# Output stage of a three-layer decoder kernel: TensorE adds the residual of five units into the PSUM bank of their tanh

**Profiler page.** The page is one execution under the profiler, slowest core; times in us unless marked ns, Lnnn a source line. Parts: engine busy times, 40 slices in busy tenths (PEclk is TensorE's granted clock), DMA queues, the critical chain, the costliest instruction groups (busy, mean ns, idle before and its releaser), DMA issues.

```text
span 525.8 us, 17929 instructions
## 1 busy us (share of the span) xinstructions
PE 499.2 (95%) x6139; PEld 441.6 (84%) x6139; DVE 449.4 (85%) x1851; ACT 440.4 (84%) x1392; POOL 323.4 (62%) x586
## 2 busy tenths in 40 slices
PE   7999999999999999999999999999999999988990
PEld 5677899999999999999999999999888889766780
DVE  3579899999999999999998999999988989864797
ACT  4777889999999999999999999998989888654597
POOL 0345667666666666666666766666666656771386
PEclk9999999999999999999999999999999999999995
DMA  5011111111111111011111011111101111100034
GB/s 200 12 54 48 42 42 33 32 42 40 40 40 40 40 40 40 23 37 40 40 40 37 26 37 40 50 30 51 41 7 48 34 41 32 33 1 2 18 144 160
DMA packets 21643, 23.60 MB, mean 45 GB/s; under 512 B 2401, under 2 KB 19426, under 8 KB 21474
## 3 DMA queue, kind: packets, MB, share of 16 engines
q1 hardware_dynamic: 21602, 23.08, 14.1%
HBM read 18.88 MB, written 4.19 MB: 44 GB/s over the span
## 4 chain that ended last, share of the span: by engine, by line
PE 77%; DVE 10%; ACT 7%; issue 3%; POOL 2%; DMA 1%; SPq 0%; POOLq 0%; DVEq 0%
PE gate_banks L415 8%; PE bank L408 8%; PE bank L409 7%; PE bank L410 7%; PE banks L531 5%; PE banks L541 4%; PE gate_banks L738 4%; PE bank L422 3%; PE banks L657 3%; PE bank L593 3%; PE bank L585 3%; PE bank L578 3%; PE banks L665 2%; PE bank L673 2%; ACT x_all L1944 2%
## 5 line engine op out<-in xcount | busy, mean ns | idle before, releaser
L415 PE MATMUL gate_banks<-state,gate_u 128*64 128x64 f32 x1536 | 69.6, 225 | 2.4 <-DVE state L2106 1.2
L415 PEld LDWEIGHTS gate_banks<-state,gate_u 128*64 128x64 f32 x1536 | 57.2, 137 | 11.2 <-DVE state L2106 2.7
L408 PE MATMUL bank<-sw_hi,x_lo 128*128 128x512 f32 x128 | 57.3, 448 | 1.1 <-POOL x_lo L2921 0.7
L409 PE MATMUL bank<-sw_lo,x_hi 128*128 128x512 f32 x128 | 51.4, 402 | 0.0
L410 PE MATMUL bank<-sw_hi,x_hi 128*128 128x512 f32 x128 | 51.3, 401 | 0.0
L1333 ACT ACTIVATE hidden<-bank,b_beta 128x256 f32<-128x256 f32 x64 | 27.0, 475 | 12.0 <-PE bank L410 11.8
L2976 POOL TENSOR_TENSOR x_lo<-x2T_all,x_hi 128x256 fp32r<-128x256 f32 x32 | 23.7, 741 | 21.3 <-ACT x_hi L1327 21.3
L2921 POOL TENSOR_TENSOR x_lo<-xT,x_hi 128x256 fp32r<-128x256 f32 x32 | 23.5, 736 | 19.5 <-ACT x_hi L1359 19.5
L2948 POOL TENSOR_TENSOR ve<-mv,ln_eps 128x2 f32<-128x2 f32 x32 | 6.3, 197 | 46.0 <-DVE mv L1982 46.0
L531 PE MATMUL banks<-wts,hidden 128*64 128x128 f32 x512 | 33.7, 274 | 0.0
L2965 POOL TENSOR_TENSOR x_lo<-x1T,x_hi 128x256 fp32r<-128x256 f32 x32 | 23.4, 730 | 16.5 <-ACT x_hi L1482 13.7
(11 more groups left out here) (229 smaller groups left out, 1950.2 us busy)
## 6 DMA issues: line engine op xcount, KB each, us to landing
xT<-x_cols SPq DMA_DIRECT2D x32, 128.0 KB, 2.1
x_mlp<-x_rows SPq DMA_DIRECT2D x32, 128.0 KB, 2.0
x_attn<-x_rows SPq DMA_DIRECT2D x32, 128.0 KB, 2.1
ctxT<-ctx_cols SPq DMA_DIRECT2D x32, 128.0 KB, 2.0
out<-x_all SPq DMA_DIRECT2D x14, 256.0 KB, 2.0
wts<-weights SPq DMA_DIRECT2D x1, 1285.0 KB, 7.5
out<-x_all SPq DMA_DIRECT2D x4, 128.0 KB, 1.7
con<-consts SPq DMA_DIRECT2D x1, 320.0 KB, 4.8
```

What stands on the lines that cost most here:

```text
L408: pe.matmul(dst, lhs_lo, rhs_hi, start=start, stop=False, skip_group_check=not start)
L409: pe.matmul(dst, lhs_hi, rhs_lo, start=False, stop=False, skip_group_check=not start)
L415: mm = pe.matmul(gate(g, k)[half, :], gate_u[:, g, half], state[:], start=False, stop=True, skip_group_check=True)
```

**Starting point.**

- time, median of 3 (lowest, highest): 527.1 us (526.62, 528.04)
- profiled execution, its own time: 527.58 us
- its span in the trace: 525.8 us
- busy share of the span: PE, DVE, ACT, POOL: 95%, 85%, 84%, 62%
- busy in 500 to 505 us: PE, DVE, ACT, POOL: 5.00, 5.00, 5.00, 4.39 us
- busy in 505 to 510 us: PE, DVE, ACT, POOL: 5.00, 5.00, 5.00, 4.38 us
- busy in 515 to 520 us: PE, DVE, ACT, POOL: 0.00, 4.92, 5.00, 4.16 us
- granted TensorE clock, 495 to 510 us / 515 to 520 us: 1.00 / 0.50

**Reference program.**

```python
def _L0_ffn_ref(x, wf, uf, bf, wi, ui, bi, wc, uc, bc, wo, uo, bo, in_c):
    def step(c, xt):
        ft = jax.nn.sigmoid(xt @ wf.T + c @ uf.T + bf)
        it = jax.nn.sigmoid(xt @ wi.T + c @ ui.T + bi)
        gt = jnp.tanh(xt @ wc.T + c @ uc.T + bc)
        return (ft * c + it * gt, None)
    c_final, _ = lax.scan(step, c0, x)
    return jnp.tanh(jnp.einsum('tbi,oi->tbo', x, wo) + c_final @ uo.T + bo)

x = _layernorm(x + attention_and_mlp(x))
x = _layernorm(x + retention(x, ctx))
x = _layernorm(x + _L0_ffn_ref(x, ...))       # the output stage is the end of this line
```

**Modification.** ON_PE names units 4, 6, 8, 10 and 12. For these TensorE adds x2 to the tanh in the bank, with one matmul for each tile (x2T_all as the stationary operand, the identity as the moving one, accumulating on the bank), issued ahead of the matmuls of the unit three later. VectorE's residual of these units is left out; their bn_stats and ScalarE's scaling read the bank instead of x2_all, and the scaling writes x2_all as before. A bank of such a unit is released by ScalarE's scaling (f_oa) instead of VectorE's residual (f_s). VectorE takes the statistics of such a unit one iteration later, ahead of the next unit's residual.

```diff
+ON_PE = [4, 6, 8, 10, 12]
...
+            by_act = lambda n: sum(1 for m, u in zip(ON_DVE[:n + 1], UNITS) if m < u[1])
+            by_dve = lambda n: sum(1 for m in range(n + 1) if m not in ON_PE)
...
+            def add_x2(n):
+
+                t0, k = UNITS[n]
+                pe.wait_ge(f_tanh, n + 1)
+                for t in range(k):
+                    mm = pe.matmul(OUT_Z[n % 6][:, t * D:(t + 1) * D], x2T_all[:, (t0 + t) * P:(t0 + t + 1) * P], ident,
+                                   start=False, stop=True, skip_group_check=True)
+                mm.then_inc(f_add_mm, 1)
+
             for n in range(5, len(UNITS)):
-                if n >= 6:
-                    pe.wait_ge(f_s, n - 5)
+                if n - 3 in ON_PE:
+                    add_x2(n - 3)
+                if n - 6 in ON_PE:
+                    pe.wait_ge(f_oa, by_act(n - 6))
+                elif n >= 6:
+                    pe.wait_ge(f_s, by_dve(n - 6))
                 tokens(n)
                 state_part(n)
...
                 for t in range(t0 + ON_DVE[n], t0 + k):
-                    ins = act.activation(tile(t), tile(t), ACT.Identity, bias=e_nb[:, t:t + 1], scale=e_rs[:, t:t + 1])
+                    summed = OUT_Z[n % 6][:, (t - t0) * D:(t - t0 + 1) * D] if n in ON_PE else tile(t)
+                    ins = act.activation(tile(t), summed, ACT.Identity, bias=e_nb[:, t:t + 1], scale=e_rs[:, t:t + 1])
                 ins.then_inc(f_oa, 1)
...
             def summed(n):
 
                 t0, k = UNITS[n]
-                dve.wait_ge(f_s, n + 1)
+                if n in ON_PE:
+                    dve.wait_ge(f_add_mm, 2 + ON_PE.index(n))
+                else:
+                    dve.wait_ge(f_s, by_dve(n))
                 for t in range(t0, t0 + k):
-                    ins = dve.bn_stats(e_st[:, t, :], tile(t))
+                    of = OUT_Z[n % 6][:, (t - t0) * D:(t - t0 + 1) * D] if n in ON_PE else tile(t)
+                    ins = dve.bn_stats(e_st[:, t, :], of)
                 ins.then_inc(f_st, 1)
...
             for n in range(len(UNITS)):
-                residual(n)
+                if n - 1 in ON_PE:
+                    summed(n - 1)
+                if n not in ON_PE:
+                    residual(n)
                 if n == 1:
                     sum_high()
                 if n >= 1:
                     moments(n - 1)
                 if n >= 3:
                     scaled(n - 3)
-                summed(n)
+                if n not in ON_PE:
+                    summed(n)
```

**Outcome.** About level: a run takes 0.35% more time than it did.

The changed kernel took 528.82 us (528.35 to 529.37, 7 runs) against 526.88 us (526.32 to 528.04, 7 runs) before: a ratio of 1.0035 (95% interval 1.0026 to 1.0044), slower by about 1.9 us. Forecast were 526.9 us and a range that ended at 528.6.

The account below looks back on a forecast made before the run. The prediction took ScalarE's tanh and scaling to set the pace where the change acts. Minus 0.7 us from PSUM reads plus 0.5 us of stalls gave about -0.2 from 527.1: 526.9 us, range 525.6 to 528.6.

Parts of the forecast that it names:

- That is work beside the pace setter, so I count it as nothing: Output stage, VectorE: removing five 0.67 us residuals, 3.4 us in all, counts as no gain because ScalarE sets the pace.
- The tail behind unit 13 is as before: End of the output stage: the work behind unit 13 stays unchanged, with no term in the sum.
- The addition ends late, its chain to the scaling is about in balance, and ScalarE's stalls come to 0.3 to 0.6 us: Units added by TensorE: 5.8 us from bank release to bias, 5.7 us ScalarE cover; stalls add 0.3 to 0.6 us.
- ScalarE gains 0.03 to 0.04 us for each of twenty scalings that read PSUM: Output stage, ScalarE: twenty scalings reading PSUM instead of SBUF take 0.6 to 0.8 us off the pace.
- The other side that the prediction named: Output stage: chain late by 0.4 us at all five units, no PSUM gain, 529.1 us; slower given 0.19.

**Why the prediction was wrong.**

The main cause of the loss is where TensorE makes the additions in its own order: behind the matmuls of another unit. In each of the five units VectorE has to wait for a sum that comes 2.1 us or more after the tanh, and its five waits, 3.65 us in all, exceed the 2.95 us of residuals that it was spared. With the additions issued one place earlier in TensorE's order, and nothing else altered, the kernel took 526.68 us instead of 528.82, against 527.04 before.

**"That is work beside the pace setter, so I count it as nothing": this step failed.** The prediction took VectorE as a follower of ScalarE, put nothing into the sum for the residuals removed, and put no price on VectorE's waits for the additions. But VectorE had hardly any slack before. Here are its residuals of units 7, 8 and 9 in the kernel before, with its other work between them and no idle time that the profile shows:

```profile
502.52 0.67 DVE L2842 TENSOR_TENSOR x_all<-x_all,bank 128x512 f32<-128x512 f32 x1
...
504.16 0.67 DVE L2842 TENSOR_TENSOR x_all<-x_all,banks 128x512 f32<-128x512 f32 x1
...
506.05 0.67 DVE L2842 TENSOR_TENSOR x_all<-x_all,banks 128x512 f32<-128x512 f32 x1
```

This pair of units cost it 3.53 us of the 3.71 us that ScalarE needed. VectorE's account from the residual of unit 3 to that of unit 14, in steps from start to start, after against before:

- five residuals less, 0.59 us each: minus 2.95 us;
- from the start of the scaling ahead of the five statistics to the start of these, 5.23 us instead of 1.15: plus 4.08 us, of which 3.65 us are the idle time (the rest is that the next instruction otherwise starts before the scaling has ended);
- statistics on the bank, 0.81 us a unit instead of 0.78: plus 0.14 us;
- moments (bn_aggr) that now directly follow the statistics that they need, 0.88 us behind their start where the next step used to come after 0.76: plus 0.58 us;
- short waits of the residuals of units 10, 12 and 14 for their tanh, which only the kernel before had: minus 0.39 us.

That is plus 1.46 us; measured from the first tanh of the stage, the residual of unit 14 starts 1.44 us later. The five waits did not cost alike. From the first tanh, the residual that follows the statistics of unit 4, 6, 8, 10 and 12 started 0.72, 0.80, 1.29, 1.32 and 1.62 us later than before. The waits of 1.07, 0.85 and 0.85 us (units 4, 8, 12) pushed VectorE back; those of 0.43 and 0.45 us (units 6 and 10) hardly did, as they are shorter than the residual that was saved.

**"The tail behind unit 13 is as before": right in its length, wrong in where it starts.** The tail is the work from unit 14 on. From the residual of unit 14 to the last scaling the kernel took 8.40 us before and 8.50 after. The prediction tied that start to ScalarE's tanh. The tanh and the residual of unit 14 after the change:

```profile
514.33 0.61 ACT L1949 ACTIVATE banks<-banks 128x512 f32<-128x512 f32 x1
...
515.89 0.67 DVE L2862 TENSOR_TENSOR x_all<-x_all,banks 128x512 f32<-128x512 f32 x1
```

and the tanh before, which VectorE followed at 515.17 us:

```profile
514.56 0.57 ACT L1932 ACTIVATE banks<-banks 128x512 f32<-128x512 f32 x1
```

The tanh came only 0.44 us later (measured from the scaling of unit 2: 16.42 us before, 16.86 after). But VectorE, pushed back by its waits, reached the residual 0.95 us after the tanh had ended; before, 0.04 us after. The latest of two engines sets that step, and only one of them was priced.

**The addition ends late, its chain to the scaling is about in balance, and ScalarE's stalls come to 0.3 to 0.6 us: the mechanism was right, the term too small.** The first addition was put at 498.7 us at the earliest; it ended at 498.15 in a trace whose output stage began 0.72 us earlier, so near 498.9 on the old clock. ScalarE stood still for the bias in units 4, 8 and 12, for 0.45, 0.38 and 0.32 us: 1.15 us. What was forecast as 5.8 us from the released bank to the bias took 6.1 (503.22 to 509.31). But ScalarE's stalls alone do not make the loss; the second engine in the same chain, VectorE, lost more.

**ScalarE gains 0.03 to 0.04 us for each of twenty scalings that read PSUM: right in size.** In the forecast sum it stood as 0.7 us off the time, which holds only while ScalarE alone sets the pace. Four scalings took 1.38 us from the start of the first to the start of what followed, against 1.53 from SBUF, so 0.04 us each. With VectorE adding in the bank, which keeps this gain and has no additions by TensorE, the kernel took 526.46 us, ratio 0.999 (0.998 to 1.0), at the edge of what can be told from no change; there the chain of waits ran over VectorE, which needed 3.54 us a pair. The Trainium skill, "VectorE: DVE Perf Modes", in the section on the TRN2 errata, gives ScalarE 172 fixed cycles from PSUM and 224 from SBUF at 1.2 GHz, an estimate of 0.043 us by that page; the measured 0.04 agrees. For VectorE the same table has 120 cycles against 58 at 0.96 GHz, an estimate of 0.065 us more for each read; here bn_stats took 285 ns instead of 275, and the measurement decides.

**The other side that the prediction named**, slower because the chain is late at all five units, named the right place. Its 529.1 us lie near the measured 528.82, but by luck: it took ScalarE as the one that loses, 0.4 us at each of five units and with no gain from PSUM, where ScalarE stalled at three units, the gain was there, and VectorE lost most.

Two rivals fell. The first is that reading the banks, holding them longer or the additions themselves cost the time: the kernel with the same additions one place earlier does all of it in 526.68 us. The second is that only unit 12, the last one ahead of the tail, costs: alone it gave 527.34 us, ratio 1.0004 (0.9992 to 1.0017), and with the other four alone the kernel still took 528.22, ratio 1.0023 (1.0013 to 1.0032). In the run with unit 12 alone TensorE had been idle for 2.67 us when the tanh ended, so nothing stood ahead of the addition; VectorE waited 0.67 us and reached the residual of unit 14 at the same 23.86 us from the first tanh as before.

Why did the queue form? For units 4 and 6 the additions stood behind whole units of matmuls with no bank to wait for, and were as late (2.2 us from the tanh to the statistics) as for units 8 to 12 (2.1 us). So the place in the order is enough to make them late. The later release of the banks adds to it in two places: ahead of the additions of units 8 and 12 TensorE waited for ScalarE's scaling, until 503.27 and 510.89 us. It was idle for only 0.15 us or less each time, but from start to start these two additions came 4.02 us after the one before, and those of units 6 and 10 came 3.60 and 3.62 us after it. So about 0.4 us of the lateness at each of the two is argued to be the release; no run separates it from the place in the order. Where no addition stood behind it, the release cost nothing: with VectorE adding in the bank TensorE waited 3.1 us for it, and the kernel took 526.46 us. The Trainium skill, "PSUM — Partial Sum Buffer", section "Engine vs sequencer instructions", says that the queues of ScalarE and VectorE are strictly first in, first out, and that matmuls start and complete in program order; the traces agree: after the tanh of unit 8 had ended, TensorE worked for another 1.02 us at unit 10 before the addition, while VectorE stood still for 0.85 us.

Even well placed, the handover brings nothing that the times can tell: from start to start an addition by TensorE takes 0.89 us where VectorE's residual took 0.59 us, and it fills TensorE to 3.60 us a pair, near ScalarE's 3.71.

**What to carry to other kernels.**

When work moves from one in-order engine to another, price the round trip: the time from the producer's end to the new engine's result, with all that stands ahead in its queue, against the time saved on the first engine. If the first engine's program has nothing else to do meanwhile, it waits, and here 2.95 us of saved work turned into 3.65 us of waits. Put such an operation directly behind the event that releases it, and let work that is only needed later stand behind it.

Where two engines are within a few per cent of each other in a stage, keep an account for both up to the point where the tail begins. An engine that does not show on a stretch's chain of waits before may be on it after.

**What had not been expected of the hardware.**

bn_stats on a PSUM bank costs nearly the same as on SBUF (285 against 275 ns for 128x128), and a float32 tensor_tensor of 128x512 that writes its sum into the bank takes 0.59 us from start to start, as one that writes SBUF does. The four float32 matmuls of an addition, eight in the records, take 0.89 us from start to start and 1.05 us to the end of the last one, at a granted clock of 1.00, the higher level (2.4 GHz). TensorE is no cheap place for an addition of 128x512.
